# A residual sum kept in its PSUM bank, and a LayerNorm apply moved from VectorE to GpSimd

## The chip, the cores and the metric

The kernel runs on 8 cores of one Trainium2 chip. Each core repeats the first three stages on all 64 batches and does its own 8 batches in the last one; no data passes between cores. Time is device microseconds of the slowest core, as the median of several runs. Engine names in the rows: PE is TensorE, PEld its weight loads, DVE is VectorE, ACT is ScalarE, POOL is GpSimd, SP is SyncE.

## The reference

Four residual stages on x (64 batches of 128 nodes by 128 features, float32), each followed by a LayerNorm without gain:

```python
x = _layernorm(x + _L0_gnn_ref(x, W, adj), axis=-1)          # masked attention, 4 heads of 32
x = _layernorm(x + _L1_gnn_ref(x, W, adj, bias), axis=-1)    # diag, upper, lower part of adj, one weight each
x = _layernorm(x + _L2_gnn_ref(x, adj, ...), axis=-1)        # normalised adj, 128 -> 256 -> 128, two batchnorms
x = _layernorm(x + _L3_gnn_ref(x, adj, ...), axis=-1)        # two graph layers, four short LSTMs
```

The batchnorms of the third stage go over all 64 x 128 rows, so nothing behind the first of them can start before all batches are through. The main loop, in which the change lies, computes the first two stages, the aggregation by the normalised adjacency, and the first product of the third stage.

## The kernel before

**Tiles.** Batches go in groups of four (GB = 4, G = 16): a tile of 128 nodes x 512 columns, 128 columns for each batch. A `Piece` is a group; the last group is two pieces of two batches. PSUM has eight banks of 512 columns, all with a fixed use in the loop: R0, R1 (queries, keys, values, neighbours, hidden), S0, S1 (scores), PTB (transposed probabilities), OB (attention output), YB (aggregate), ZB (the second stage's product, four batches side by side).

**Order.** One pass of the loop is a turn; turn c does its stages for several groups at once. Each engine has its list written out by hand (TURN_PE, TURN_ACT, TURN_DVE, TURN_POOL) and does it strictly in that order; semaphores (`need(engine, semaphore, value)`) tie the engines together. A number beside a stage is the lag: for the stages of a batch, the batch is 4c + number; for the stages of a group, the group is c + number. So ("mix", -9) is the last batch of group c-3, and ("mix", -8) the first batch of group c-2. TensorE's list, which stays as it is:

```python
TURN_PE = (
    ("aggregate", -9), ("queries", 1), ("scores", 0), ("transpose", -1), ("mix", -9), ("keys", 1),
    ("attend", -2), ("scores", 1), ("aggregate", -8), ("attend", -1), ("transpose", 0), ("scores", 2),
    ("mix", -8), ("hidden", -4), ("aggregate", -7), ("scores", 3), ("attend", 0), ("transpose", 1),
    ("aggregate", -6), ("values", 1), ("neighbours", -3), ("mix", -7), ("mix", -6), ("transpose", 2),
    ("attend", 1))
```

**The first norm.** GpSimd's `first_sum` adds x to the attention output in the tile `attn`. VectorE takes the statistics of that (`x1_stats`, L815; `x1_moments`, L821), GpSimd makes the reciprocal root (`x1_rstd`, L1005 and L1007), VectorE applies (`x1_apply`, four TENSOR_SCALAR of 128x128 at L825) into the tile `x1`. ScalarE and GpSimd split `x1` into a high and a low part (`x1_high`, L687; `x1_low`, L1027) for the matmuls of `aggregate`, and GpSimd adds the bias (`x1_biased`, L1036).

**The second norm.** `aggregate` (into YB), ScalarE's `sums_out` (L679) and `mix` (L496, three products for a batch, which the rows count as x6; into ZB) make the second stage's product. When the four batches of a group are in ZB, VectorE's `second_sum` (L874) adds ZB to `x1` and writes the sum into `x1`, in SBUF, which frees ZB: `mix` of the next group's first batch waits for `s1_done`, the semaphore of that sum. Then follow `x2_stats` (L815), `x2_moments` (L821), `x2_rstd` on GpSimd, and `x2_apply` (L825 again) into `x2`, which `neighbours` (L533) reads.

**Others that the prediction names.** `max` is L911, `probs_low` L833, `attention_scale` L842, `attention_out` L848, `probs_high` L673, `transpose` L505, `exp` L707, `q_low` L1053, `k_low` L1058, `xt_low` L1068, `v_third` L1044. After turn 15 a tail written out stage by stage finishes the last groups; then come the batchnorms, the second product and the LSTMs.

Of the kernel before, what the change touches and what calls it, by code (L numbers as in the profile page):

```python
# [18 lines left out]
ALU = mybir.AluOpType  # L19
# [7 lines left out]
GB = 4  # L27
G = B // GB
# [7 lines left out]
STEPS = 4  # L36
GATES = 4
EPS = 1e-5
WORK_A = 8456
BUFS_B = 3  # L40
WORK_B = BUFS_B * HID * T
WORK_C = 3108
# [41 lines left out]
def build(nc, io):  # L84
    with ExitStack() as ctx:
# [85 lines left out]
        ln_st = carve(3, GB, 6)  # L171
        ln_mv = carve(3, GB, 2)
        ln_rs = carve(3, GB)

        def halves(name, shape):
            return [sb(f"{name}_{part}", shape, F32R, side="right", scope=work_a) for part in ("hi", "lo")]
# [38 lines left out]
        with nc.Block() as block:  # L215
# [70 lines left out]
        s1_done, st1, mv1, ve1, rs1, x2_done, x2_kept = (  # L286
            sem("s1_done"), sem("st1"), sem("mv1"), sem("ve1"), sem("rs1"), sem("x2_done"), sem("x2_kept"))
        g_hi = sem("g_hi")
        g_mm, h_mm, h_out, h_stat = sem("g_mm"), sem("h_mm"), sem("h_out"), sem("h_stat")

        class Piece:
# [46 lines left out]
        def x1_of(pc):  # L338

            return (attn if pc.group == G - 1 else x1)[:, pc.par, :]  # L340


        TWO_BANKS = (G - 2) * GB

        def y_bank(y):
# [25 lines left out]
        TURN_DVE = (  # L371
            ("agg_low", -4), ("max", 0), ("second_sum", -3), ("probs_low", -1), ("attention_scale", -2),
            ("attention_out", -2), ("x2_stats", -3), ("x2_moments", -3), ("max", 1), ("attention_scale", -1),
            ("attention_out", -1), ("probs_low", 0), ("max", 2), ("x2_apply", -3), ("x1_stats", -1),
            ("max", 3), ("x1_moments", -1), ("attention_scale", 0), ("hidden_stats_1", -4), ("probs_low", 1),
            ("attention_out", 0), ("v_left", 1), ("x1_apply", -1), ("hidden_stats_0", -5),
            ("attention_scale", 1), ("probs_low", 2), ("attention_out", 1))
        TURN_POOL = (
            ("x1_low_0", -2), ("x1_low_1", -2), ("v_third", 0), ("q_low", 1), ("x2_rstd", -3),
            ("first_sum", -1), ("k_low", 1), ("xt_low", 2), ("x1_rstd", -1), ("x1_biased", -2))  # L380

        FIRST = {TURN_PE: (("queries", 1), ("keys", 1), ("values", 1)),
                 TURN_ACT: (("q_high", 1), ("k_high", 1), ("q_full", 1), ("k_full", 1), ("v_first", 1), ("xt_high", 2),
# [12 lines left out]
        with nc.Block() as block:  # L396
# [65 lines left out]
            def _(pe):  # L462
# [23 lines left out]
                def mix(y):  # L486

                    group, b = divmod(y, GB)
                    if y == 0:
                        pe.wait_ge(w_l1_loaded, 16)  # L490
                    need(pe, y_out, y + 1)
                    if b == 0:

                        need(pe, s1_done, group)
                    for k in range(3):
                        mm = pe.matmul(z_bank(y)[:, b * D:(b + 1) * D], agg3[:, b % 2, k * N:(k + 1) * N],  # L496
                                       w_l1[:, k, :], start=(k == 0), stop=(k == 2))
                    mm.then_inc(z_mm, 1)
# [287 lines left out]
            def _(dve):  # L786
# [71 lines left out]
                def x1_moments(pc):  # L858
                    ln_moments(0, st0, mv0, pc)

                def x1_apply(pc):
                    need(dve, rs0, pc.index + 1)
                    if pc.group < G - 1:

                        need(dve, x1b_done, pc.index - 1)
                        need(dve, x2_done, pc.index - 1)
                    ln_apply(0, attn[:, pc.par, :], x1_of(pc), x1_done, pc)

                def second_sum(pc):

                    need(dve, z_mm, pc.batches)
                    need(dve, x1b_done, pc.index + 1)
                    x1_cols = x1_of(pc)[:, pc.cols]
                    dve.tensor_tensor(x1_cols, z_bank(pc.batches - 1)[:, pc.cols], x1_cols, ALU.add).then_inc(s1_done, 1)  # L874

                def x2_stats(pc):
                    need(dve, s1_done, pc.index + 1)
                    need(dve, ve1, pc.index)
                    ln_stats(second_norm(pc), x1_of(pc), st1, pc)

                def x2_moments(pc):
                    ln_moments(second_norm(pc), st1, mv1, pc)
# [1 line left out]
                def x2_apply(pc):  # L884
                    need(dve, rs1, pc.index + 1)
                    need(dve, g_mm, min(pc.index, G - 1))
                    need(dve, x2_kept, min(pc.group, OWN_G))
                    ln_apply(second_norm(pc), x1_of(pc), x2, x2_done, pc)

                def agg_low(pc):  # L890

# [23 lines left out]
                def turn(t):  # L915
                    for stage, at in stages(t, TURN_DVE):
                        if stage == "max":
                            masked_max(at)
                        elif stage == "agg_low":
                            agg_low(pieces[at])  # L920
                        elif stage == "probs_low":
                            probs_low(at)
                        elif stage == "attention_scale":
                            attention_scale(at)
                        elif stage == "attention_out":
                            attention_out(at)
                        elif stage == "second_sum":
                            second_sum(pieces[at])
                        elif stage == "x2_stats":
                            x2_stats(pieces[at])  # L930
                        elif stage == "x2_moments":
                            x2_moments(pieces[at])
                        elif stage == "x2_apply":
                            x2_apply(pieces[at])
                        elif stage in ("hidden_stats_0", "hidden_stats_1"):
                            hidden_stats(at, (int(stage[-1]),))
                        elif stage == "x1_stats":
                            x1_stats(pieces[at])
                        elif stage == "x1_moments":
                            x1_moments(pieces[at])  # L940
                        elif stage == "x1_apply":
                            x1_apply(pieces[at])
                        else:

                            need(dve, v_first, at + 1)
                            need(dve, v_third, at)
                            dve.tensor_tensor(v_rest.rearrange("p (c v) -> p c v", v=HD),
                                              R0[:].rearrange("p (c v) -> p c v", v=HD),
                                              v_heads(at % 2, 0)[:, :, 0:HD], ALU.subtract).then_inc(v_left, 1)
                    if t.c == -1:  # L950
                        dve.wait_ge(pe_setup, 1)
                        dve.tensor_scalar(ahat_t[:], YB[:, 0:N], degs[:, 5:6], None, ALU.mult).then_inc(dve_setup, 1)
                        dve.wait_ge(pe_setup, 2)
                        dve.tensor_copy(row_bias[:], ZB[:, 0:3 * D].rearrange("p (a d) -> p a d", a=3)) \
                           .then_inc(dve_setup, 1)
# [9 lines left out]
                attention_scale(B - 1)  # L965
                attention_out(B - 1)
                second_sum(pieces[G - 3])
                x1_apply(pieces[LAST_A])
                x1_stats(pieces[LAST_B])
                x1_moments(pieces[LAST_B])  # L970
                x2_stats(pieces[G - 3])
                x2_moments(pieces[G - 3])
                x1_apply(pieces[LAST_B])
                x2_apply(pieces[G - 3])
                second_sum(pieces[G - 2])
                x2_stats(pieces[G - 2])
# [21 lines left out]
            def _(pool):  # L998
# [8 lines left out]
                    pool.tensor_tensor(ln_rs[:, i, at], ln_rs[:, i, at], neg_half[:, at], ALU.pow).then_inc(done, 1)  # L1007

                def x1_rstd(pc):
                    rstd(0, mv0, ve0, rs0, pc)  # L1010

                def x2_rstd(pc):
                    need(pool, x2_done, pc.index)
# [25 lines left out]
                def turn(t):  # L1039
                    for stage, at in stages(t, TURN_POOL):  # L1040
# [9 lines left out]
                        elif stage == "q_low":  # L1050
                            need(pool, q_hi_done, at + 1)
                            need(pool, q_out, at + 1)
                            pool.tensor_tensor(q_parts[:, 1, :], q_full, q_parts[:, 0, :].bitcast(F32), ALU.subtract) \  # L1053
                                .then_inc(q_lo_done, 1)
                        elif stage == "k_low":
                            need(pool, k_hi_done, at + 1)
                            need(pool, k_out, at + 1)
                            pool.tensor_tensor(k_parts[:, 1, :], k_full, k_parts[:, 0, :].bitcast(F32), ALU.subtract) \  # L1058
                                .then_inc(k_lo_done, 1)
                        elif stage == "first_sum":  # L1060
                            first_sum(pieces[at])
                        elif stage == "x2_rstd":
                            x2_rstd(pieces[at])
                        elif stage == "x1_rstd":
                            x1_rstd(pieces[at])
                        else:
                            need(pool, xt_hi_done, at + 1)
                            pool.tensor_tensor(xt_lo[:], xt_in[:, at % 2, :], xt_hi[:].bitcast(F32),  # L1068
                                               ALU.subtract).then_inc(xt_lo_done, 1)
# [15 lines left out]
                first_sum(pieces[LAST_A])  # L1085
                x1_low(pieces[G - 2])
                x1_rstd(pieces[LAST_A])
                first_sum(pieces[LAST_B])
                x1_biased(pieces[G - 2])
                x1_rstd(pieces[LAST_B])  # L1090
                x1_low(pieces[LAST_A])
                x2_rstd(pieces[G - 3])
                x1_low(pieces[LAST_B])
# [609 lines left out]
```

## Time and profile before

| | |
|---|---|
| median of 3 runs | 434.26 us (433.85 to 435.86) |
| span of the profiled execution, slowest core | 436.1 us (cores: 429.4 to 436.1) |
| busy share of that span | PE 89%, PEld 72%, DVE 81%, ACT 68%, POOL 50% |
| main loop with its turns 0 to 15 | about 26 to 277 us |
| granted TensorE clock | 1.00 to 300 us, about 0.8 behind it on this core |

The span runs from the first to the last instruction of the slowest core (core 5). No other time of the profiled execution is given; its span lies 1.8 us above the median of the runs. A turn in the middle of the loop takes about 17 us.

### The profile page before, as it was taken

Reading aid. Unit: us, or ns where it says so; the run is one execution under the profiler, and the core shown is the slowest. Engines: PE = TensorE matmul, PEld = TensorE weight load, DVE = VectorE, ACT = ScalarE, POOL = GpSimd, SP = SyncE. Lnnn points to the kernel's source line nnn. Section 1 sums busy time; section 2 is a strip of 40 time slices with the busy share of each in tenths; the row PEclk is TensorE's granted clock in tenths of the full one; section 3 lists DMA queues with packets and bytes.
Section 4 is the critical chain, followed back from the end, with each engine's and each line's share of the span. In section 5 each row is a group of like instructions: output and inputs, shape, how many; then the busy total and the mean of one; then the engine's idle time right before and its main releaser. Section 6 shows DMA issues by size and latency. Waiting matters only on the chain. (4 is left out here: it accounts for less than half of the span.)

```text
span 436.1 us, 10217 instructions; the slowest of 8 cores (429.4 to 436.1 us)
## 1 busy us (share of the span) xinstructions
PE 386.8 (89%) x3283; PEld 314.7 (72%) x3283; DVE 351.3 (81%) x1465; ACT 298.1 (68%) x689; POOL 217.3 (50%) x253
## 2 busy tenths in 40 slices
PE   5887898999989989989889889787799789899993
PEld 2466787988878888889789789675354377667682
DVE  5548799999999999999999999888699752642335
ACT  3379997888888889889888887535786233543450
POOL 4546676766856666766767654660666310000002
PEclk9999999999999999999999999999988888888887
DMA  3794766456356355455454350000600000000001
GB/s 84 161 212 102 159 140 128 95 115 133 81 117 143 77 123 120 98 116 110 90 129 98 85 110 2 2 3 0 192 2 0 0 2 0 2 0 0 1 2 48
DMA packets 38279, 33.59 MB, mean 77 GB/s; under 512 B 4177, under 2 KB 29650, under 8 KB 38098
## 3 DMA queue, kind: packets, MB, share of 16 engines
q1 hardware_dynamic: 38226, 32.94, 34.3%
q8 instruction: 27, 0.44, 0.4%
q14 instruction: 26, 0.21, 0.2%
HBM read 11.43 MB, written 0.52 MB: 27 GB/s over the span
## 5 line engine op out<-in xcount | busy, mean ns | idle before, releaser
L707 ACT ACTIVATE work_a<-work_a 128x128 f32<-128x128 f32 x256 | 82.1, 399 | 0.5 <-DVE work_a L911 0.5
L825 DVE TENSOR_SCALAR work_a<-work_a 128x128 f32<-128x128 f32 x128 | 70.0, 605 | 1.4 <-POOL work_a L1007 1.4
L911 DVE CUSTOM_DVE_ANT_0 work_a<-bank,mask 128x128 f32<-128x128 f32 x256 | 58.7, 283 | 9.8 <-issue 9.7
L505 PE MATMUL bank<-ident,work_a 128*128 128x128 f32 x256 | 40.3, 280 | 19.8 <-DVE probs_lo L833 12.6
L496 PE MATMUL bank<-w_l,work_a 128*128 128x128 f32 x384 | 51.1, 276 | 1.6 <-DVE work_a L874 1.6
L673 ACT ACTIVATE probs_hi<-bank 128x512 f16<-128x512 f32 x64 | 38.0, 594 | 16.2 <-PE bank L505 16.0
L496 PEld LDWEIGHTS bank<-w_l,work_a 128*128 128x128 f32 x384 | 47.0, 192 | 2.5 <-issue 1.9
L564 PE MATMUL bank<-k_head,q_pairs 128*128 128x256 f32 x256 | 43.9, 294 | 2.4 <-issue 1.4
L833 DVE SCALAR_TENSOR_TENSOR probs_lo<-bank,probs_hi 128x512 f16<-128x512 f32 x64 | 43.0, 671 | 3.3 <-ACT probs_hi L673 3.0
L505 PEld LDWEIGHTS bank<-ident,work_a 128*128 128x128 f32 x256 | 27.0, 140 | 25.2 <-issue 22.4
L517 PEld LDWEIGHTS bank<-v_parts,probs_hi 128*128 128x128 f16 x768 | 34.6, 96 | 9.6 <-issue 6.2
L679 ACT COPY work_a<-bank 128x384 f32<-128x384 f32 x64 | 30.6, 479 | 15.6 <-PE bank L469 15.3
L517 PE MATMUL bank<-v_parts,probs_hi 128*128 128x34 bf16 x768 | 39.2, 178 | 1.8 <-DVE probs_lo L833 1.3
L564 PEld LDWEIGHTS bank<-k_head,q_pairs 128*128 128x128 f32 x256 | 36.5, 191 | 5.5 <-issue 4.3
L1647 POOL TENSOR_TENSOR ln_ve<-ln_mv,eps_wide 128x4 f32<-128x4 f32 x2 | 0.4, 202 | 73.8 <-DVE ln_mv L1634 73.8
L517 PE MATMUL bank<-v_parts,probs_lo 128*128 128x34 bf16 x512 | 37.0, 177 | 0.0
L1005 POOL TENSOR_TENSOR work_a<-work_a,eps_wide 128x4 f32<-128x4 f32 (+1 forms) x34 | 6.7, 198 | 57.5 <-DVE work_a L821 52.8
L1007 POOL TENSOR_TENSOR work_a<-work_a,neg_half_wide 128x4 f32<-128x4 f32 (+1 forms) x34 | 33.3, 980 | 2.7
L1027 POOL TENSOR_TENSOR x_lo<-work_a,x_hi 128x256 fp32r<-128x256 f32 x32 | 23.2, 728 | 21.1 <-ACT x_hi L687 20.2
L95 PE MATMUL bank<-idle_operand 128*128 128x512 bf16 x96 | 29.9, 454 | 3.5 <-PEq L1151 1.6
L517 PEld LDWEIGHTS bank<-v_parts,probs_lo 128*128 128x128 f16 x512 | 30.9, 96 | 0.0
L1225 ACT ACTIVATE work_b<-wide,bn_fin 128x512 f32<-128x512 f32 x32 | 24.0, 807 | 7.0 <-DVE bn_fin L1134 4.2
(182 smaller groups left out, 1064.0 us busy)
## 6 DMA issues: line engine op xcount, KB each, us to landing
q_pairs<-q_parts SPq DMA_DIRECT2D x64, 128.0 KB, 2.4
k_head<-k_parts SPq DMA_DIRECT2D x64, 128.0 KB, 2.8
work_a<-in_xt SPq DMA_DIRECT2D x16, 256.0 KB, 4.2
k_head<-k_parts SPq DMA_DIRECT2D x64, 64.0 KB, 2.1
work_a<-in_x SPq DMA_DIRECT2D x16, 256.0 KB, 4.5
lstm_w<-in_lstm_w SPq DMA_DIRECT2D x1, 2048.0 KB, 10.1
out<-fin SPq DMA_DIRECT2D x2, 256.0 KB, 2.1
wqkv<-in_wqkv SPq DMA_DIRECT2D x1, 192.0 KB, 3.2
```

The source lines that it names most:

```text
L95: pe.matmul(out[:], idle_operand[:, 0:128], idle_operand[:], start=True, stop=True)
L496: mm = pe.matmul(z_bank(y)[:, b * D:(b + 1) * D], agg3[:, b % 2, k * N:(k + 1) * N], w_l1[:, k, :], start=(k == 0), stop=(k == 2))
L505: mm = pe.transpose(PTB[:, h * N:(h + 1) * N], scores[:, b % 2, h * N:(h + 1) * N], ident[:])
L517: mm = pe.matmul(OB[:, h * VW:(h + 1) * VW], p[:, b % 2, h * N:(h + 1) * N], v_parts[:, group % 2, v, vb, h * VW:(h + 1) * VW], start=(k = ...
L564: mm = pe.matmul((S0, S1)[b % 2][:, 2 * pair * N:2 * (pair + 1) * N], q_pairs[:, par, pair, slot * N:(slot + 1) * N], k_head[:, par, part, ...
L673: act.mul(probs_hi[:, b % 2, :], PTB[:], PROB_SCALE).then_inc(pt_hi, 1)
L679: act.copy(agg3[:, y % 2, :], y_bank(y)[:, 0:3 * N]).then_inc(y_out, 1)
L707: e = act.activation(scores[:, b % 2, cols], scores[:, b % 2, cols], ACT.Exp, bias=neg_max[:, b % 2, h:h + 1], scale=-1.0)
L825: op = dve.tensor_scalar(dst[:, b * D:(b + 1) * D], src[:, b * D:(b + 1) * D], ln_mv[:, i, b, 0:1], ln_rs[:, i, b:b + 1], ALU.subtract, AL ...
L833: dve.scalar_tensor_tensor(probs_lo[:, b % 2, :], PTB[:], PROB_SCALE, probs_hi[:, b % 2, :], ALU.mult, ALU.subtract).then_inc(pt_out, 1)
L911: op = dve.tensor_tensor_reduce(scores[:, b % 2, cols], (S0, S1)[b % 2][:, cols], mask[:], -1.0, 3.0e38, ALU.add, ALU.min, neg_max[:, b % ...
L1007: pool.tensor_tensor(ln_rs[:, i, at], ln_rs[:, i, at], neg_half[:, at], ALU.pow).then_inc(done, 1)
```

## The change

In the loop and up to group 12 (IN_PSUM = 13), `second_sum` writes its sum back into ZB, and `x2_stats` and `x2_apply` read it there. So ZB is free only when `x2_apply` has read it, and `mix` of the next group's first batch waits for `x2_done`. In VectorE's list `x2_apply` goes ahead of the turn's third `max`. The first norm's applies move from VectorE to the end of GpSimd's list, as four TENSOR_SCALAR each that add a negated mean (a new instruction of 128x4 ahead of them) and multiply by the reciprocal root; `x1_biased` goes ahead of `x1_rstd`. The tail's order changes to match.

```diff
--- before.py
+++ after.py
@@ -36,7 +36,7 @@
 STEPS = 4
 GATES = 4
 EPS = 1e-5
-WORK_A = 8456
+WORK_A = 8460
 BUFS_B = 3
 WORK_B = BUFS_B * HID * T
 WORK_C = 3108
@@ -171,6 +171,7 @@
         ln_st = carve(3, GB, 6)
         ln_mv = carve(3, GB, 2)
         ln_rs = carve(3, GB)
+        neg_mean = carve(GB)
 
         def halves(name, shape):
             return [sb(f"{name}_{part}", shape, F32R, side="right", scope=work_a) for part in ("hi", "lo")]
@@ -286,6 +287,7 @@
         s1_done, st1, mv1, ve1, rs1, x2_done, x2_kept = (
             sem("s1_done"), sem("st1"), sem("mv1"), sem("ve1"), sem("rs1"), sem("x2_done"), sem("x2_kept"))
         g_hi = sem("g_hi")
+        nm0 = sem("nm0")
         g_mm, h_mm, h_out, h_stat = sem("g_mm"), sem("h_mm"), sem("h_out"), sem("h_stat")
 
         class Piece:
@@ -338,6 +340,12 @@
         def x1_of(pc):
 
             return (attn if pc.group == G - 1 else x1)[:, pc.par, :]
+
+        IN_PSUM = G - 3
+
+        def s1_of(pc):
+
+            return ZB if pc.index < IN_PSUM else x1_of(pc)
 
 
         TWO_BANKS = (G - 2) * GB
@@ -371,13 +379,13 @@
         TURN_DVE = (
             ("agg_low", -4), ("max", 0), ("second_sum", -3), ("probs_low", -1), ("attention_scale", -2),
             ("attention_out", -2), ("x2_stats", -3), ("x2_moments", -3), ("max", 1), ("attention_scale", -1),
-            ("attention_out", -1), ("probs_low", 0), ("max", 2), ("x2_apply", -3), ("x1_stats", -1),
+            ("attention_out", -1), ("probs_low", 0), ("x2_apply", -3), ("max", 2), ("x1_stats", -1),
             ("max", 3), ("x1_moments", -1), ("attention_scale", 0), ("hidden_stats_1", -4), ("probs_low", 1),
-            ("attention_out", 0), ("v_left", 1), ("x1_apply", -1), ("hidden_stats_0", -5),
+            ("attention_out", 0), ("v_left", 1), ("hidden_stats_0", -5),
             ("attention_scale", 1), ("probs_low", 2), ("attention_out", 1))
         TURN_POOL = (
             ("x1_low_0", -2), ("x1_low_1", -2), ("v_third", 0), ("q_low", 1), ("x2_rstd", -3),
-            ("first_sum", -1), ("k_low", 1), ("xt_low", 2), ("x1_rstd", -1), ("x1_biased", -2))
+            ("first_sum", -1), ("k_low", 1), ("xt_low", 2), ("x1_biased", -2), ("x1_rstd", -1), ("x1_apply", -1))
 
         FIRST = {TURN_PE: (("queries", 1), ("keys", 1), ("values", 1)),
                  TURN_ACT: (("q_high", 1), ("k_high", 1), ("q_full", 1), ("k_full", 1), ("v_first", 1), ("xt_high", 2),
@@ -491,7 +499,10 @@
                     need(pe, y_out, y + 1)
                     if b == 0:
 
-                        need(pe, s1_done, group)
+                        if group <= IN_PSUM:
+                            need(pe, x2_done, group)
+                        else:
+                            need(pe, s1_done, group)
                     for k in range(3):
                         mm = pe.matmul(z_bank(y)[:, b * D:(b + 1) * D], agg3[:, b % 2, k * N:(k + 1) * N],
                                        w_l1[:, k, :], start=(k == 0), stop=(k == 2))
@@ -858,25 +869,18 @@
                 def x1_moments(pc):
                     ln_moments(0, st0, mv0, pc)
 
-                def x1_apply(pc):
-                    need(dve, rs0, pc.index + 1)
-                    if pc.group < G - 1:
-
-                        need(dve, x1b_done, pc.index - 1)
-                        need(dve, x2_done, pc.index - 1)
-                    ln_apply(0, attn[:, pc.par, :], x1_of(pc), x1_done, pc)
 
                 def second_sum(pc):
 
                     need(dve, z_mm, pc.batches)
                     need(dve, x1b_done, pc.index + 1)
-                    x1_cols = x1_of(pc)[:, pc.cols]
-                    dve.tensor_tensor(x1_cols, z_bank(pc.batches - 1)[:, pc.cols], x1_cols, ALU.add).then_inc(s1_done, 1)
+                    dve.tensor_tensor(s1_of(pc)[:, pc.cols], z_bank(pc.batches - 1)[:, pc.cols],
+                                      x1_of(pc)[:, pc.cols], ALU.add).then_inc(s1_done, 1)
 
                 def x2_stats(pc):
                     need(dve, s1_done, pc.index + 1)
                     need(dve, ve1, pc.index)
-                    ln_stats(second_norm(pc), x1_of(pc), st1, pc)
+                    ln_stats(second_norm(pc), s1_of(pc), st1, pc)
 
                 def x2_moments(pc):
                     ln_moments(second_norm(pc), st1, mv1, pc)
@@ -885,7 +889,7 @@
                     need(dve, rs1, pc.index + 1)
                     need(dve, g_mm, min(pc.index, G - 1))
                     need(dve, x2_kept, min(pc.group, OWN_G))
-                    ln_apply(second_norm(pc), x1_of(pc), x2, x2_done, pc)
+                    ln_apply(second_norm(pc), s1_of(pc), x2, x2_done, pc)
 
                 def agg_low(pc):
 
@@ -938,8 +942,6 @@
                             x1_stats(pieces[at])
                         elif stage == "x1_moments":
                             x1_moments(pieces[at])
-                        elif stage == "x1_apply":
-                            x1_apply(pieces[at])
                         else:
 
                             need(dve, v_first, at + 1)
@@ -965,12 +967,10 @@
                 attention_scale(B - 1)
                 attention_out(B - 1)
                 second_sum(pieces[G - 3])
-                x1_apply(pieces[LAST_A])
                 x1_stats(pieces[LAST_B])
                 x1_moments(pieces[LAST_B])
                 x2_stats(pieces[G - 3])
                 x2_moments(pieces[G - 3])
-                x1_apply(pieces[LAST_B])
                 x2_apply(pieces[G - 3])
                 second_sum(pieces[G - 2])
                 x2_stats(pieces[G - 2])
@@ -1007,7 +1007,24 @@
                     pool.tensor_tensor(ln_rs[:, i, at], ln_rs[:, i, at], neg_half[:, at], ALU.pow).then_inc(done, 1)
 
                 def x1_rstd(pc):
+
+                    need(pool, mv0, pc.batches)
+                    at = slice(pc.slots.start, pc.slots.stop)
+                    pool.tensor_scalar(neg_mean[:, at], ln_mv[:, 0, at, 0], -1.0, 0.0, ALU.mult, ALU.add).then_inc(nm0, 1)
                     rstd(0, mv0, ve0, rs0, pc)
+
+                def x1_apply(pc):
+
+                    need(pool, nm0, pc.index + 1)
+                    need(pool, rs0, pc.index + 1)
+                    if pc.group < G - 1:
+
+                        need(pool, s1_done if pc.index - 1 <= IN_PSUM else x2_done, pc.index - 1)
+                    for b in pc.slots:
+                        cols = slice(b * D, (b + 1) * D)
+                        op = pool.tensor_scalar(x1_of(pc)[:, cols], attn[:, pc.par, cols], neg_mean[:, b:b + 1],
+                                                ln_rs[:, 0, b:b + 1], ALU.add, ALU.mult)
+                    op.then_inc(x1_done, 1)
 
                 def x2_rstd(pc):
                     need(pool, x2_done, pc.index)
@@ -1063,6 +1080,8 @@
                             x2_rstd(pieces[at])
                         elif stage == "x1_rstd":
                             x1_rstd(pieces[at])
+                        elif stage == "x1_apply":
+                            x1_apply(pieces[at])
                         else:
                             need(pool, xt_hi_done, at + 1)
                             pool.tensor_tensor(xt_lo[:], xt_in[:, at % 2, :], xt_hi[:].bitcast(F32),
@@ -1085,9 +1104,11 @@
                 first_sum(pieces[LAST_A])
                 x1_low(pieces[G - 2])
                 x1_rstd(pieces[LAST_A])
+                x1_apply(pieces[LAST_A])
                 first_sum(pieces[LAST_B])
                 x1_biased(pieces[G - 2])
                 x1_rstd(pieces[LAST_B])
+                x1_apply(pieces[LAST_B])
                 x1_low(pieces[LAST_A])
                 x2_rstd(pieces[G - 3])
                 x1_low(pieces[LAST_B])

```

## Rows read from the trace of the kernel before

**Rows 1.** The first line of the page.
```profile
span 436.1 us, 10217 instructions; the slowest of 8 cores (429.4 to 436.1 us)
```

**Rows 2.** Busy time by stretch: after the ramp, mid loop, after the loop.
```profile
core 5: us, PE busy (x) PEld busy (x) DVE busy (x) ACT busy (x) POOL busy (x), PEclk, DMA share, GB/s
26.00:46.00 20.00, 15.61 (x201) 12.58 (x199) 15.22 (x88) 18.46 (x48) 12.62 (x14) 1.00 0.67 137
186.00:206.00 20.00, 18.75 (x215) 17.33 (x212) 19.89 (x93) 17.70 (x45) 12.54 (x14) 1.00 0.53 110
320.00:345.00 25.00, 23.26 (x64) 11.15 (x63) 22.98 (x38) 13.25 (x18) 13.29 (x12) 0.81 0.00 1
```

**Rows 3.** Timeline of VectorE in one turn: start, length, instruction, count.
```profile
140.89 1.54 DVE L825 TENSOR_SCALAR work_a<-work_a 128x128 f32<-128x128 f32 x4
...
145.26 0.69 DVE L874 TENSOR_TENSOR work_a<-bank,work_a 128x512 f32<-128x512 f32 x1
...
147.88 0.28 DVE L821 BATCH_NORM_AGGREGATE work_a<-work_a 128x2 f32<-128x6 f32 x3
...
149.95 0.28 DVE L911 CUSTOM_DVE_ANT_0 work_a<-bank,mask 128x128 f32<-128x128 f32 x1
...
150.79 3.18 DVE L825 TENSOR_SCALAR work_a<-work_a 128x128 f32<-128x128 f32 x4
```

**Rows 4.** Timeline of TensorE over the same turn; idle before in brackets.
```profile
144.30 0.83 PE L496 MATMUL bank<-w_l,work_a 128*128 128x128 f32 x6
...
148.73 0.83 PE L496 MATMUL bank<-w_l,work_a 128*128 128x128 f32 x6
...
157.28 0.63 PE L505 MATMUL bank<-ident,work_a 128*128 128x128 f32 x4 [0.67 <-ACT work_a L707]
160.79 0.63 PE L505 MATMUL bank<-ident,work_a 128*128 128x128 f32 x4 [0.60 <-DVE probs_lo L833]
161.25 0.83 PE L496 MATMUL bank<-w_l,work_a 128*128 128x128 f32 x6
```

**Rows 5.** Timeline of turn 3: the first second sum and the product before.
```profile
60.30 0.83 PE L496 MATMUL bank<-w_l,work_a 128*128 128x128 f32 x6
...
61.17 0.69 DVE L874 TENSOR_TENSOR work_a<-bank,work_a 128x512 f32<-128x512 f32 x1 [0.38 <-PE bank L496]
```

**Rows 6.** Waits of TensorE from 60.3 to 277 us: total, times, longest.
```profile
PE bank L505 <- DVE probs_lo L833: 9.6, 14, 1.8
PE bank L505 <- ACT work_a L707: 6.6, 10, 0.7
PE bank L533 <- DVE work_a L825: 0.9, 1, 0.9
```

**Rows 7.** Timeline of GpSimd over the same turn.
```profile
142.96 1.53 POOL L1027 TENSOR_TENSOR x_lo<-work_a,x_hi 128x256 fp32r<-128x256 f32 x2 [1.39 <-ACT x_hi L687]
...
148.30 0.20 POOL L1005 TENSOR_TENSOR work_a<-work_a,eps_wide 128x4 f32<-128x4 f32 x1 [1.47 <-DVE work_a L821]
148.58 1.02 POOL L1007 TENSOR_TENSOR work_a<-work_a,neg_half_wide 128x4 f32<-128x4 f32 x1
...
152.60 1.28 POOL L1068 TENSOR_TENSOR xt_lo<-work_a,xt_hi 128x512 fp32r<-128x512 f32 x1 [0.49 <-ACT xt_hi L757]
...
157.25 1.27 POOL L1036 TENSOR_TENSOR work_a<-work_a,row_bias 128x512 f32<-128x512 f32 x1
```

**Rows 8.** Lines L825, L848, L1639: shortest, median, longest ns; starts.
```profile
L825 DVE TENSOR_SCALAR work_a<-work_a x128: 329/339/1403, 44.0 to 299.5; 128x128 f32<-128x128 f32 x128
...
L848 DVE TENSOR_TENSOR work_a<-bank,work_a x64: 272/287/293, 31.8 to 280.3; 128x128 f32<-128x128 f32 x64
...
L1639 DVE TENSOR_SCALAR fin<-bank,ln_mv,ln_rs x8: 402/406/411, 431.0 to 433.2; 128x128 f32<-128x128 f32 x8
```

**Rows 9.** GpSimd instructions of 128x128: two tensors read, and one.
```profile
L1204 POOL TENSOR_TENSOR w_lo<-w2t,w_hi 128x128 fp32r<-128x128 f32 x1 | 0.5, 453 | 0.1
L1202 POOL CAST w_hi<-w2t 128x128 fp32r<-128x128 f32 x1 | 0.3, 290 | 0.0
```

**Rows 10.** Timeline of VectorE after the loop.
```profile
286.50 1.95 DVE L825 TENSOR_SCALAR work_a<-work_a 128x128 f32<-128x128 f32 x4 [0.94 <-POOL work_a L1007]
```

## The prediction

> **What bounds the kernel now.** I read first the page and the busy time by stretch. Mid loop VectorE is busy 19.89 of 20 us, TensorE 18.75, GpSimd 12.54 [rows 2]: VectorE sets the pace and TensorE is little behind. The span is 436.1 us [rows 1]; the median of the runs, 434.26, lies 1.8 below it. Changes are worked out in microseconds of that execution and added to the median.
>
> Then the timelines of one turn. TensorE's mix(-9) starts at 144.30 and again at 161.25: a turn takes 16.95 us [rows 4]. In it VectorE spends 3.18 us on the second norm's four applies and 1.54 on the first norm's [rows 3], while the shortest of these instructions takes 329 ns and the longest 1403 [rows 8]. They stretch while GpSimd works; VectorE's small reads of PSUM do not: 64 of them lie between 272 and 293 ns [rows 8].
>
> Last the waits of TensorE. From 60.3 to 277 us its matmuls waited 9.6 + 6.6 + 0.9 = 17.1 us for others, almost all of it ahead of the transposes, twice a turn, 0.67 and 0.60 us [rows 4, 6]. That is all that a faster VectorE can win in the loop.
>
> **What the change gives.** On VectorE the first norm's applies go (1.44 us, four starts 0.36 apart). The second norm's read PSUM: of such instructions the trace has eight, whose starts go from 431.0 to 433.2, 0.32 apart, each 0.406 long [rows 8]. Four take 3 x 0.32 + 0.41 = 1.37 us for 3.18. So VectorE's work in a turn falls by 1.44 + 1.8 = 3.2 us to about 13.7. Statistics from PSUM I take at no extra cost, as L848 is no longer from PSUM than its length asks. A sum written to PSUM by VectorE is in no row: below at 0.60 us as now, above perhaps 0.15 more; I take 0.69 us, its length now.
>
> The page "VectorE: DVE Perf Modes" of the Trainium skill says (Why PSUM operands drop a tier) that a PSUM operand takes the double rate from fp32 applies. The rows agree: 406 ns against 329 at the least. By that rule alone, with nothing gained from GpSimd, the four would cost 0.3 us more a turn instead of 1.8 less.
>
> **What it adds: a wait in the middle of TensorE's list.** mix(-8), the first product of group c-2, writes ZB, and now has to wait for x2_apply of group c-3, which is done in the same turn. Before, it waited for the second sum alone, which was over at 145.95, and it started at 148.73 without idle time, 4.43 us behind the start of mix(-9) [rows 3, 4]. What the new wait needs, from mix(-9)'s start on:
>
> - mix(-9) to the start of the second sum: 0.87 us, from turn 3, where the sum had waited for nothing else [rows 5].
> - The second sum to the apply's place: in the new list the apply follows probs_low(0), where max(2) stood, so 149.95 - 145.26 = 4.69 us [rows 3]. In this stretch VectorE has no idle time. It holds the sum, probs_low(-1), the two attention stages of batch -2, statistics and moments, max(1), the attention stages of -1 and probs_low(0). Nothing in it is shortened by the change.
> - GpSimd's root doesn't delay that: moments end at 148.16, the root at 148.58 + 1.02 = 149.60, 0.35 ahead of 149.95 [rows 3, 7].
> - The applies: 1.37 us. The signal to TensorE: 0.1, an estimate from 0.04 the other way (60.30 + 0.83 to 61.17 [rows 5]).
>
> Sum 7.03 us, so mix(-8) starts 2.60 us later behind mix(-9). Queued behind it in TensorE are hidden, aggregate(-7), scores(3), attend(0) and all the rest of the turn. VectorE's third max has its scores and runs meanwhile, but the fourth waits for scores(3), so VectorE runs dry too, and its 3.2 us of relief turn into idle time.
>
> From mix(-8) to the next mix(-9) TensorE needs 161.25 - 148.73 = 12.52 us, less its idle 0.67 + 0.60: 11.25. With VectorE relieved both of these waits should go: max(2) ends 0.8 us after the hold, so exp(2) is done long before transpose(2), and probs_low(2) is no longer behind the first norm's applies. The new turn is 7.03 + 11.25 = 18.28 us against 16.95. The hold occurs for groups 1 to 13, that is 13 times (turns 3 to 15): 13 x 2.60 = +33.8 us, less the 17.1 us of old waits: **+16.7 us**.
>
> **GpSimd's new work.** A tensor_scalar is not in its rows. Below: 0.29 us (one tensor read); above: 0.45 (two) [rows 9], doubled to 0.9 for two operations and pointer scalars. I take 0.45, as it reads one tensor but does two operations: 1.8 us for four, and 0.2 for the negated mean. Counted from mix(-8)'s start, xt_low ends at +5.15 (152.60 + 1.28 - 148.73); x1_biased 1.27, negated mean 0.2, epsilon and root 1.3 follow; the applies begin at +8.0 and end at +9.8 [rows 7]. The high parts that ScalarE makes of them were finished at 142.96, 11.2 behind the mix(-8) of the turn before (one period ahead of 148.73), less 0.66 of idle: 10.5, so they begin at +10.1. That holds at 0.52 us an apply. Behind it GpSimd has 1.47 us idle ahead of the second norm's root [rows 7], so up to some 0.87 an apply only cover is lost. Cost: nothing, and 4 us per 1 us an apply above 0.87.
>
> The page "GPSIMD Engine Reference" (Engine selection) advises VectorE for elementwise work, GpSimd being about half as fast with two inputs and near line rate with one. By the half as fast, an apply would be near 0.7 us, still inside the cover, and the sum would stay.
>
> **Ramp and tail.** In turns 0 to 2 TensorE has no hold, and the applies removed stood beside other work: 0, at most -1. In the tail four of the pieces' applies and two negated means (2.2 us) go ahead of the second norm's root in GpSimd's list, and VectorE already waited 0.94 us for it [rows 10]; against it stand shorter lists on VectorE. I take +0.7 (-0.5 to +2). Behind the loop nothing changes.
>
> Sum: 16.7 + 0.7 = +17.4, 434.3 + 17.4 = 451.7; **I predict 452 us**, 4% slower.
>
> **Rivals.**
>
> 1. *The bank is free in time; faster.* If the hold didn't bind, TensorE would only lose its old waits: 434.3 - 17.1 = 417. For it speaks that VectorE has 3.2 us to spare per turn. Against it, all of the 4.69 us stands between one product of TensorE and the next, so running ahead doesn't help. It decides at 17.1 / 13 = 1.3 us: the bank would have to be read out 5.75 us after mix(-9)'s start instead of 7.03. Chance 4%.
>    The page "Perfetto Trace Analysis" (Matmuls) would have independent groups rotate through PSUM banks, so that emptying one overlaps the next group's products. Here four batches share one bank, and the change has it emptied later; by that rule the forecast's sign holds.
> 2. *GpSimd is late.* At 1.2 us an apply, 4 x 0.33 = 1.3 us more a turn, 13 times: 452 + 17 = 469. For it: its root of four elements takes 1.02 us, so its prices are odd. Against: 0.29 for a 128x128 copy. 5%.
> 3. *The second applies still stretch under GpSimd,* so that the change does not do on VectorE what it should: 3.18 us instead of 1.37, +1.8 a turn on the held path: 452 + 23 = 475. first_sum and k_low lie beside them. Against: L848's 64 even lengths. 4%.
> 4. *TensorE's clock falls in the loop.* It is 1.00 there, with the engine 78% to 94% busy, and 0.81 later on [rows 2]. At 0.81 the 11.25 us grow by 2.6: 13 x 2.6 = +34, 486. Stalls of 22% had left it at 1.00. 3%.
> 5. *The hold is half hidden,* because some work of the 4.69 us is quicker with fewer neighbours: +5 to +9 us, 439 to 443; within 0.5%: only if 1.3 us of it vanish. 6% and 2%.
>
> The forecast itself gets 76%, with a range of its own of 447 to 458 (hold 2.60 +- 0.25 us, 13 times, and the tail). For 8 in 10 the range is 444 to 460. A measurement of this kernel tells about 0.5% from no change. Faster by more than that: 4%; within: 3%; slower: 93%.
>
> **What the profile after would show.** The mix(-8) group with 2.6 us of idle before it, released by DVE L-apply, some 33 us in total and 13 times; a turn of 18.3 us; mix(-9) to mix(-8) 7.0 us; the waits ahead of the transposes gone; applies from the bank at 0.41 us each, none stretched; VectorE at 75% of the loop, TensorE at 86%; GpSimd's tensor_scalar near 0.45 us. Wrong would make it: a hold under 1.3 us, old waits that stay (each us a turn is 13 us), an apply on GpSimd above 0.9 us, or a clock below 1.00 before 300 us.

## The result, and the profile after

| | median | runs | ratio to before (95% interval) |
|---|---|---|---|
| before | 434.50 us | 433.85 to 435.86 | |
| changed kernel | 465.51 us | 465.36 to 468.4 | 1.0726 (1.07 to 1.0752) |

The change costs 31 us, where 17.4 were forecast: the right sign, and too small by 13.6 us. The time lies outside the range. Two of the later executions were in a second, slower state, with a lower clock on one die; all times and ranges here are of the others.

First the waits of TensorE in the changed kernel from 60 to 310 us (total, times, longest):

```profile
PE bank L507 <- DVE work_a L836: 33.0, 13, 2.8
PE bank L575 <- issue: 1.3, 1, 1.3
PE bank L516 <- DVE probs_lo L844: 0.4, 1, 0.4
```

The first row is the new wait: the first product of a group (now L507) waits for the second norm's applies (now L836), 13 times, 33.0 us. The forecast had 33.8. The old waits [rows 6] are down from 17.1 us to 0.4. These two terms alone make +16, near the forecast sum. Something else took 13 to 15 us, and the starts of the second sum on VectorE show where:

```profile
178.99 0.70 DVE L877 TENSOR_TENSOR bank<-bank,work_a 128x512 f32<-128x512 f32 x1 [0.17 <-PE bank L507]
...
197.06 0.70 DVE L877 TENSOR_TENSOR bank<-bank,work_a 128x512 f32<-128x512 f32 x1 [0.17 <-PE bank L507]
...
216.63 0.70 DVE L877 TENSOR_TENSOR bank<-bank,work_a 128x512 f32<-128x512 f32 x1 [0.17 <-PE bank L507]
...
234.68 0.70 DVE L877 TENSOR_TENSOR bank<-bank,work_a 128x512 f32<-128x512 f32 x1 [0.17 <-PE bank L507]
```

There are two kinds of turn: 18.07 and 18.05 us, and between them one of 19.57. Forecast were 18.28 for all; in the kernel before, nine of the twelve distances between its first thirteen sums are 16.93 to 16.96. Of the twelve in the changed kernel (64.58 to 291.40 us), seven are of the long kind.

Two pieces of TensorE's timeline, right behind a hold, in a long turn and in the short one that follows, show the difference:

```profile
203.28 0.91 PE L507 MATMUL bank<-w_l,work_a 128*128 128x128 f32 x6 [2.51 <-DVE work_a L836]
...
204.50 0.52 PE L477 MATMUL bank<-agg_lo,w1t_hi 128*128 128x512 f32 x1
204.81 0.63 PE L477 MATMUL bank<-agg_hi,w1t_hi 128*128 128x512 f32 x1
...
222.86 0.91 PE L507 MATMUL bank<-w_l,work_a 128*128 128x128 f32 x6 [2.50 <-DVE work_a L836]
...
224.06 0.39 PE L477 MATMUL bank<-agg_lo,w1t_hi 128*128 128x512 f32 x1
224.29 0.40 PE L477 MATMUL bank<-agg_hi,w1t_hi 128*128 128x512 f32 x1
```

The holds are alike, 2.51 and 2.50 us. But 1.2 to 1.5 us after the first has ended, the same matmuls take 0.52 and 0.63 us instead of 0.39 and 0.40. The busy time by stretch gives the granted clock of the same two places, of the place behind the first hold, and of the loop, in the column behind POOL (1.00 is full speed):

```profile
core 7: us, PE busy (x) PEld busy (x) DVE busy (x) ACT busy (x) POOL busy (x), PEclk, DMA share, GB/s
204.00:208.00 4.00, 4.00 (x17) 3.42 (x15) 0.78 (x4) 1.40 (x3) 0.00 (x0) 0.58 0.62 129
224.00:228.00 4.00, 4.00 (x44) 3.67 (x44) 1.07 (x10) 2.98 (x7) 1.21 (x1) 1.00 0.62 114
71.00:75.00 4.00, 4.00 (x38) 3.91 (x38) 1.30 (x10) 2.17 (x6) 1.47 (x2) 0.57 0.50 98
66.00:300.00 234.00, 200.71 (x2143) 185.13 (x2142) 173.49 (x936) 174.06 (x436) 159.19 (x209) 0.93 0.41 93
```

At 9 of the 13 holds the clock falls to 0.50 for some 3.4 us, behind the thirteenth for 6.8: 1.2 GHz instead of 2.4. Such a stretch is called a spell below. Seven of the nine make the seven long distances. The first is hidden in a short one: the first distance is 18.04 us with its spell, and 16.58 in a kernel below whose holds are filled. The ninth lies behind the thirteenth sum. On the other cores 7 to 9 of the 13 holds have a spell. Before, the clock was 1.00 in the whole loop on the core of [rows 2]. TensorE is the fullest engine of the loop (200.71 of 234 us), and a spell goes into the turn: 19.57 - 18.05 = 1.5 us.

The new instructions cost what was put down for them. VectorE's applies from the bank, and GpSimd's applies (shortest, median, longest ns):

```profile
L836 DVE TENSOR_SCALAR work_a<-bank,work_a x52: 402/402/407, 69.3 to 297.1; 128x128 f32<-128x128 f32 x52
...
L1025 POOL TENSOR_SCALAR work_a<-work_a x64: 446/447/452, 44.3 to 318.4; 128x128 f32<-128x128 f32 x64
```

None of the 52 is stretched, against 1403 ns at the longest before [rows 8]. The second sum takes 0.70 us into the bank against 0.69 into SBUF [rows 3].

### The profile page after: what moved, and what is told of

Read it like the earlier page. It is cut to its first block and busy times, and to the rows that moved or that the text cites. A ratio compares the mean times of both kernels' runs of the same rounds, so it can differ in the third digit from the quotient of the medians.

```text
span 466.6 us, 10238 instructions; the slowest of 8 cores (459.1 to 466.6 us)
## 1 busy us (share of the span) xinstructions
PE 390.6 (84%) x3283; PEld 320.1 (69%) x3283; DVE 310.9 (67%) x1401; ACT 295.1 (63%) x689; POOL 246.3 (53%) x334
## 5 line engine op out<-in xcount | busy, mean ns | idle before, releaser
L507 PE MATMUL bank<-w_l,work_a 128*128 128x128 f32 x384 | 54.7, 287 | 35.6 <-DVE work_a L836 33.0
L507 PEld LDWEIGHTS bank<-w_l,work_a 128*128 128x128 f32 x384 | 48.9, 198 | 38.7 <-issue 38.1
L575 PE MATMUL bank<-k_head,q_pairs 128*128 128x256 f32 x256 | 46.4, 307 | 6.5 <-issue 3.4
L711 ACT ACTIVATE wide<-bank,bn1p 128x512 f32<-128x512 f32 (+1 forms) x34 | 22.3, 664 | 41.6 <-PE bank L477 41.5
L575 PEld LDWEIGHTS bank<-k_head,q_pairs 128*128 128x128 f32 x256 | 39.6, 205 | 9.5 <-issue 8.2
L1087 POOL TENSOR_TENSOR xt_lo<-work_a,xt_hi 128x512 fp32r<-128x512 f32 x15 | 19.2, 1281 | 45.3 <-ACT xt_hi L768 45.2
L821 DVE MEMSET idle_words<- 128x1 f32 x98 | 5.8, 59 | 53.5 <-PE bank L516 53.5
L516 PEld LDWEIGHTS bank<-ident,work_a 128*128 128x128 f32 x256 | 28.7, 143 | 5.3 <-issue 4.1
L95 PE MATMUL bank<-idle_operand 128*128 128x512 bf16 x96 | 27.3, 423 | 3.8 <-PEq L1172 1.9
```

Of the source, the lines that this page charges most:

```text
L95: pe.matmul(out[:], idle_operand[:, 0:128], idle_operand[:], start=True, stop=True)
L516: mm = pe.transpose(PTB[:, h * N:(h + 1) * N], scores[:, b % 2, h * N:(h + 1) * N], ident[:])
L575: mm = pe.matmul((S0, S1)[b % 2][:, 2 * pair * N:2 * (pair + 1) * N], q_pairs[:, par, pair, slot * N:(slot + 1) * N], k_head[:, par, part, ...
```

## The experiments

The theory after this: the loss is one wait in one place, made of the hold itself (33.0 us less the old waits) and of the spells at 1.2 GHz that go with it. Rivals: the GpSimd half costs (its instructions, or data that comes late), the bank itself costs, or the lower clock only goes with long turns that have another cause.

**The GpSimd half alone.** The sum stays in SBUF; the applies are on GpSimd.

```diff
-        IN_PSUM = G - 3
+        IN_PSUM = 0
```

> The GpSimd half alone: the sum stays in SBUF, the first product of a group waits for the second sum as before, the first norm's applies are on GpSimd. Theory (the held bank and the clock spells behind it cost everything, the GpSimd half gains): no wait ahead of the first product, VectorE 15.4 us a turn and TensorE 15.7, a turn of 15.8 to 16.1, granted clock 1.00 in the loop, 418 to 424 us. Rival (the applies on GpSimd cost the 13 us that the forecast missed): clearly above 434 us.

Measured: 426.83 us, ratio 0.9814 (0.9793 to 0.9836). The sign rules the rival out: this half gains 8 us. It is 3 us short of the theory's range. A turn takes 15.68 us, in which both engines are nearly full (mid loop 19.65 of 20 us on TensorE, 19.41 on VectorE). The second norm's applies from SBUF still stretch under GpSimd, though less than before: four in 2.74 us in the row below, against 3.18 [rows 3].

```profile
180.02 2.74 DVE L836 TENSOR_SCALAR work_a<-work_a 128x128 f32<-128x128 f32 x4
```

```profile
186.00:206.00 20.00, 19.65 (x223) 18.19 (x223) 19.41 (x90) 18.69 (x49) 16.51 (x23) 1.00 0.49 123
```

**The PSUM half alone.** The kernel before with the sum in its bank, the wait, and the applies ahead of the third max; the first norm's applies stay on VectorE.

```diff
-                        need(pe, s1_done, group)
+                        if group <= IN_PSUM:
+                            need(pe, x2_done, group)
+                        else:
+                            need(pe, s1_done, group)
...
-                ln_stats(second_norm(pc), x1_of(pc), st1, pc)
+                ln_stats(second_norm(pc), s1_of(pc), st1, pc)
```

> The PSUM half alone: the sum in its bank, the first norm's applies stay on VectorE in their old place, the second norm's applies ahead of the third max as in the changed kernel. Theory: the hold is the same 2.5 us, since nothing between the two products has changed; VectorE's 1.5 us more a turn stand in its idle time but for some 0.5 us; clock spells as in the changed kernel; 465 to 472 us. Rival (the GpSimd half is part of the loss): 450 to 458 us.

Measured: 467.25 us, 1.0745 (1.072 to 1.0771). As the theory had it: the whole loss is in this half, and the two halves don't add: of the 8 us that GpSimd's half gains alone, 1.7 at most are left beside the hold. Nine of the 13 holds have a spell here too. TensorE's waits from 66 to 270 us, where eleven of the holds lie:

```profile
PE bank L505 <- DVE work_a L834: 28.1, 11, 2.6
```

**The hold filled with idle matmuls.** Nine products of a tile of zeros go ahead of each held product, into the bank R0, which is free at this point once its readers are through. `keep_clock` is not new: the kernel before calls it in nine other places.

```diff
+                        if 0 < group <= IN_PSUM:
+                            need(pe, v_left, min(group + 3, G))
+                            need(pe, q_out, min(group + 4, G))
+                            keep_clock(pe, R0, 9)
                         if group <= IN_PSUM:
                             need(pe, x2_done, group)
```

> The changed kernel with nine idle matmuls of 128x512 into the free bank R0 ahead of each held product (1.9 us at 2.4 GHz), so that the hold is filled and not shortened. Theory (13 us of the loss are spells at 1.2 GHz behind the holds): granted clock 1.00 through the loop, every turn 18.1 us instead of 18.0 or 19.6, 451 to 455 us. Rival (the long turns have another cause, and the lower clock only goes with them): within 2 us of 465.5.

Measured: 450.92 us (449.3 to 452.23), 1.0379 (1.0342 to 1.0416). TensorE around one hold, and the stretch of the loop:

```profile
190.84 2.12 PE L95 MATMUL bank<-idle_operand 128*128 128x512 bf16 x9
193.40 0.94 PE L511 MATMUL bank<-w_l,work_a 128*128 128x128 f32 x6 [0.45 <-DVE work_a L840]
```

```profile
66.00:290.00 224.00, 217.35 (x2288) 187.90 (x2287) 174.53 (x942) 176.05 (x444) 160.06 (x210) 1.00 0.41 96
```

The product starts 6.13 us behind the second sum, against 6.23 in the changed kernel, and yet the clock stays at 1.00, every turn takes 17.99 us in the middle of the loop, and 14.6 us are gone. At most 1.3 of them are the 0.1 us a hold. The matmuls compute nothing that is used. So some 13 to 14 us of the 31 were the clock's, and the idle time in the hold brought the spells; the rival, that the clock only goes with long turns, falls. This kernel is what the forecast described, and its 450.9 lies by the 452 forecast, in part by luck (see the last part of the next section).

**Part of the hold filled.** Four idle matmuls instead of nine: of the 2.5 us of a hold 1.5 are left idle.

> Four idle matmuls ahead of each held product instead of nine, so that a third of the hold is filled. Theory (a spell needs the long hold without work): few or no spells, 451 to 456 us. Rival (every hold left with over 1 us idle can bring a spell): 458 to 465 us.

Measured: 453.9 us (451.91 to 454.52), 1.0411 (1.0377 to 1.0445). Waits of TensorE from 64 to 300 us:

```profile
PE bank L511 <- DVE work_a L840: 20.2, 13, 1.8
```

One of the 13 holds is followed by a spell: the last, the one with 1.8 us left idle. A turn takes 17.98 us.

**The hold longer.** The applies behind the third max again.

```diff
-            ("attention_out", -1), ("probs_low", 0), ("x2_apply", -3), ("max", 2), ("x1_stats", -1),
+            ("attention_out", -1), ("probs_low", 0), ("max", 2), ("x2_apply", -3), ("x1_stats", -1),
```

> The changed kernel with the second norm's applies behind the third max again, so that each of the 13 holds is 0.84 us longer. Theory: 13 x 0.84 = 11 us more, and spells at 1.2 GHz in up to 5 turns more at 1.5 us: 476 to 484 us. Rival (the hold is partly hidden by work that VectorE has to do anyway): 465 to 471 us.

Measured: 485.55 us, 1.1147 (1.1109 to 1.1185), a little over the theory's range. From 64 to 330 us:

```profile
PE bank L507 <- DVE work_a L836: 44.4, 13, 3.6
```

The holds take 11.4 us more (44.4 against 33.0), and now all 13 have a spell (the granted clock falls to 0.50 in each turn); a turn takes 20.4 us. Eleven of the 20 us more are the hold. Four more holds have a spell, and one more has a spell of twice the length, so about 5 x 1.5 us are the spells.

**The wait without the bank.** The sum goes to SBUF, and the wait that it doesn't need is kept.

```diff
-            return ZB if pc.index < IN_PSUM else x1_of(pc)
+            return x1_of(pc)
```

> The changed kernel with the sum in SBUF, but with the new wait kept, so that the first product of a group waits for the second norm's applies though nothing needs it. Theory (the wait is the loss; the bank only shortens the applies inside it): the applies stretch under GpSimd from 1.36 to some 2.7 us, so the hold grows by 1.3 us a turn: 465 + 13 x 1.3 = 482, and with spells at the low clock in more of the turns up to 490 us. Rival (writing and reading the bank costs in itself): below 465 us.

Measured: 493.97 us, 1.136 (1.1322 to 1.1397), over the 490 of the theory. The waits from 64 to 300 us, with eleven of the holds:

```profile
PE bank L507 <- DVE work_a L836: 42.0, 11, 3.9
```

The wait alone makes the loss. With the bank it is 28 us less (466 against 494): the applies inside the hold no longer stretch, so that all 13 holds are 33.0 us instead of 50.9, and 9 of them have a spell instead of 13. The rival falls.

**The product moved behind the hold.** Nothing is taken away but the place of the wait.

```diff
-            ("mix", -8), ("hidden", -4), ("aggregate", -7), ("scores", 3), ("attend", 0), ("transpose", 1),
+            ("hidden", -4), ("aggregate", -7), ("scores", 3), ("attend", 0), ("transpose", 1), ("mix", -8),
```

> The changed kernel with the group's first product moved in TensorE's list from ahead of the hidden product to behind the second transpose, 3.4 us of other work later. Theory (the loss is this one wait's place): no hold, clock 1.00, TensorE the bound with 15.7 us of work a turn, 417 to 424 us. Rival (reading and writing the bank on VectorE or the applies on GpSimd cost in themselves): above 430 us.

Measured: 417.11 us, 0.9593 (0.9564 to 0.9622). Faster than both kernels. Waits of TensorE from 64 to 250 us, and a stretch mid loop:

```profile
PE bank L528 <- issue: 0.3, 1, 0.3
PE bank L507 <- DVE work_a L836: 0.2, 1, 0.2
```

```profile
186.00:206.00 20.00, 20.00 (x242) 18.52 (x242) 18.36 (x104) 18.87 (x48) 17.09 (x22) 1.00 0.54 116
```

TensorE is busy 20.00 of 20 us; a turn takes 15.30 us. Rival 1 of the prediction, the bank free in time, had been priced at this time, 417; the changed kernel's own order of TensorE keeps it from getting there.

**The same, with the sum in SBUF.**

> The first product moved behind the second transpose, the first norm's applies on GpSimd, but the sum in SBUF. Theory: without the bank there was no hold to remove (the turn of the GpSimd half alone is 15.68 us with VectorE full, its applies from SBUF stretched), so nothing changes: 425 to 429 us; what the bank is worth where nothing waits for it is then the 10 us to 417. Rival (the new order of TensorE alone gives the gain): 415 to 420 us.

Measured: 446.32 us (444.45 to 446.98), 1.0238 (1.0205 to 1.0271). Neither the theory nor the rival: the move alone is harmful, some 19 us slower than the GpSimd half with TensorE's old order. VectorE's applies and GpSimd's work beside them, in the timeline:

```profile
173.85 4.68 DVE L836 TENSOR_SCALAR work_a<-work_a 128x128 f32<-128x128 f32 x4
```

```profile
173.46 1.28 POOL L1038 TENSOR_TENSOR work_a<-work_a 128x512 f32<-128x512 f32 x1
174.70 1.28 POOL L1075 TENSOR_TENSOR k_parts<-work_a,k_parts 128x512 fp32r<-128x512 f32 x1
175.93 1.28 POOL L1087 TENSOR_TENSOR xt_lo<-work_a,xt_hi 128x512 fp32r<-128x512 f32 x1
177.17 1.27 POOL L1053 TENSOR_TENSOR work_a<-work_a,row_bias 128x512 f32<-128x512 f32 x1
```

In this order four of GpSimd's instructions stand back to back beside the applies, and VectorE's four take 4.68 us: each as long as one of GpSimd's. Median over all 64: 1304 ns, against 346 in the GpSimd half alone and 402 from the bank. The page "GPSIMD Engine Reference" of the Trainium skill (Specifications) lists GpSimd's SBUF interfaces as shared with VectorE, with contention for VectorE's instructions in a 2-port perf mode or with two SBUF inputs. The stretched row and the even 402 ns from the bank agree with a shared interface; no run shows in which mode the applies from SBUF run. A turn takes 17.61 us. What the bank is worth where nothing waits for it is thus 2.3 us a turn in this order. TensorE waits here too, from 66 to 270 us 13.6 us for ScalarE's copy out of YB and 3.8 for the applies:

```profile
PE bank L507 <- ACT work_a L690: 13.6, 12, 1.2
PE bank L544 <- DVE work_a L836: 3.8, 11, 1.3
```

VectorE is the fuller engine (19.36 of 20 us against 18.42 mid loop), but how the 19 us divide between its applies and these waits stays open.

**The product moved, without the GpSimd half.**

> The sum in its bank and the first product behind the second transpose, but the first norm's applies left on VectorE (the GpSimd half undone). Theory: VectorE has about 15.1 us of work a turn if its remaining applies from SBUF stay at 1.5 us, just under TensorE's 15.3, so the gain of the 417 us kernel is the bank's; the applies stand ahead of the turn's last low part of the probabilities, so some 0.3 us a turn is lost: 417 to 424 us. Rival (the GpSimd half carries a large part of the gain): 428 to 435 us.

Measured: 415.45 us (414.82 to 415.96), 0.9566 (0.9542 to 0.959). The kernel with both halves ran beside it:

> The kernel with the sum in its bank, the applies on GpSimd and the first product behind the second transpose, on the same chip as the one beside it: 417 us again, within 2 us; the difference between the two is what the GpSimd half is worth.

Measured: 416.83 us (415.57 to 419.07), 0.96 (0.9563 to 0.9636). The two can't be told apart: their ranges overlap, and 1.4 us is 0.3%. The stretch mid loop of the one without the GpSimd half:

```profile
186.00:206.00 20.00, 20.00 (x226) 18.78 (x225) 19.80 (x109) 19.24 (x49) 15.75 (x16) 1.00 0.51 116
```

TensorE is full either way, with VectorE just behind it. Once the hold is gone, the GpSimd half has nothing left to give; it gains (8 us) in the kernel before, where the applies from SBUF keep VectorE full.

| | us a turn | holds, longest | spells in the loop | median |
|---|---|---|---|---|
| nine fillers | 17.99 | 0.7 us left idle | 0 | 450.9 |
| four fillers | 17.98 | 1.8 us left idle | 1 of 13 | 453.9 |
| changed kernel | 18.05 or 19.57 | 2.8 us | 9 of 13 | 465.5 |
| hold longer | 20.4 | 3.6 us | 13 of 13 | 485.6 |
| wait without the bank | 20.9 | 4.8 us | 13 of 13 | 494.0 |
| product moved | 15.30 | none | 0 | 417.1 |

## Why the prediction was right or wrong

**Who sets the pace, and what VectorE can give: right.** The old waits were put at 17.1 us in the loop; 0.4 are left.

**The new wait, its place, its count and its length: right.** 13 holds, 33.8 us forecast and 33.0 measured. From the second sum to the held product it is 222.86 - 216.63 = 6.23 us, where 7.03 - 0.87 = 6.16 were forecast. The short turns take 18.05 us for 18.28. The halves run alone put all of the loss in the bank's half, and the product moved behind the hold puts it in the wait.

**The prices: right.** 402 ns for VectorE's applies from the bank (406 taken), 447 for GpSimd's (450 taken), 0.70 us for the sum. That GpSimd's new work is hidden is borne out by the PSUM half alone, which without that work is no faster (467.25). Rivals 2 and 3 fall by these rows, rivals 1 and 5 by the 33.0 us of waits.

**TensorE's clock: wrong, and this is the step that failed.** The sum took the 11.25 us behind the hold at a granted clock of 1.00. The case that it falls was rival 4, with a chance of 3%, and the reason against it was one row: 15.61 of 20 us busy and a clock of 1.00 [rows 2]. A busy share over 20 us says nothing about how the idle time lies in it. There it was in pieces of up to 1.5 us; the change puts 2.5 us in one piece, once a turn. The row held no idle time of that length, so it could not speak for or against.

The trace of before could, on its other cores. At the end of the loop TensorE sits idle for 1.8 us in one piece on every core, and there the clock falls to 0.50 on four of the eight; core 5, which the prediction read, is not among them. Core 0, a row of TensorE and a stretch:

```profile
275.44 1.08 PE L505 MATMUL bank<-ident,work_a 128*128 128x128 f32 x4 [1.75 <-DVE probs_lo L833]
...
275.00:279.00 4.00, 3.56 (x51) 3.43 (x52) 2.89 (x11) 1.20 (x3) 2.20 (x4) 0.57 0.00 0
```

With this row beside it, rival 4 would have asked for a chance well above 3%.

The rival's price was badly built too: it took the 0.81 of a later stage as a level in which the whole loop would run. What came was 0.50 for 3.4 us at 9 of 13 holds. Measured by the filled hold, it costs 465.5 - 450.9 = 14.6 us, of which up to 1.3 are the holds' own: all of the 13.6 that were missing, within a microsecond.

**Ramp and tail: too low, but small.** From the thirteenth second sum to the fourteenth the changed kernel takes 313.71 - 291.40 = 22.3 us against 280.55 - 262.90 = 17.65 before. With the hold filled it is 296.19 - 276.66 = 19.5, so 2.8 of the 4.7 us are the clock again: this is the spell of 6.8 us. The root that the tail waits for came late as forecast, but by more:

```profile
320.80 1.93 DVE L836 TENSOR_SCALAR work_a<-work_a 128x128 f32<-128x128 f32 x4 [3.38 <-POOL work_a L1007]
```

VectorE waits 3.38 us instead of 0.94 [rows 10]; with the hold filled it waits 3.38 too, so this is not the clock's. The first second sum comes at 64.58 us on this core, against 62.7 on the same core before; on both, one spell of 3.4 us lies ahead of it, between 46 and 52 us, before any hold. Over all runs and cores the first sum lies between 58.2 and 64.9 us, and from 61.6 on where there is such an early spell. Early spells come in kernels with and without holds, and the rest of the spread stays open.

**The sum without the clock: near, and in part by luck.** From the first second sum to the fourteenth the filled kernel takes 233.49 us and the kernel before 219.38, which makes +14.1 where 16.7 were forecast: from a held product to the next turn's mix(-9) TensorE takes about 11.0 us, not 11.25, and a turn takes 17.99 instead of 18.28. The whole difference is 16.4, so about 2.3 us lie ahead of or behind these sums, where 0.7 were put down. The two misses have opposite signs.

## What to carry to other kernels

Keeping a result in the bank where it was summed makes the bank's next product wait for the last reader. In a list done in order that wait stops everything behind the product, so walk from the product that fills the bank to the last read and compare with the work that TensorE has in between: here 6.2 us of chain from the second sum on against 3.6 us of work, and moving one entry of the list by 3.4 us of other work turned 465 us into 417. When a forecast puts new idle time on TensorE, ask in how long a piece it comes, look on every core of the trace of before for such pieces and for the granted clock behind them, and add a term for it.

## What the runs showed of the hardware

- The granted clock fell to 0.50 at holds of about 2.5 us, at moments from 0.8 us before the hold's end to 1.4 behind it, stayed there for 3.4 us, or 6.8, and went back to 1.00. Like holds gave unlike answers: 2.51 us with a spell and 2.50 without (the timelines of the changed kernel). At the holds of the runs: none behind idle pieces of up to 0.7 us or of 1.5, 1 of 13 where the last one was 1.8, 9 of 13 at about 2.5, 13 of 13 at about 3.4. What decides it in a single case was not settled.
- Matmuls on zeros, whose result nobody reads, kept the clock at 1.00 in the loop.
- A VectorE apply of 128x128 from SBUF took 0.33 to 1.40 us, the long ones beside GpSimd's work; the same from PSUM 0.40 every time. The form that is slower at its best (0.40 against 0.33) is the faster one where GpSimd is busy.
